# Sums of squares packed over 128 partitions by DMA, and Newton's steps in one row

**Profile.** One profiled execution on the slowest core, in us unless ns is written; L12 is line 12 of the kernel. 1 busy time (PEld: TensorE's weight loads), 2 busy tenths in 40 slices (PEclk: granted clock), 3 DMA queues, 4 the chain that ended last, 5 costly groups with the idle time before them and its releaser, 6 DMA issues.

```text
span 1342.1 us, 22471 instructions
## 1 busy us (share of the span) xinstructions
PE 1174.7 (88%) x7560; PEld 570.1 (42%) x7560; DVE 731.6 (55%) x1001; ACT 899.0 (67%) x1203; POOL 482.0 (36%) x551
## 2 busy tenths in 40 slices
PE   5889989799997989989899898989989898997765
PEld 1345444344443444444444444444444444444431
DVE  5565555556445556545656546555545555654533
ACT  6778667586865677667677666767676677865340
POOL 1243425243252434415243252533424243342310
PEclk9999999999999999999999899999999999999887
DMA  3417143250623416143251523425142351515320
GB/s 110 111 38 171 37 112 94 72 151 17 157 64 95 112 54 153 32 111 97 73 149 37 139 64 96 110 56 151 32 129 78 92 129 54 145 32 130 83 67 20
DMA packets 78465, 122.68 MB, mean 91 GB/s; under 512 B 7952, under 2 KB 34576, under 8 KB 78352
## 3 DMA queue, kind: packets, MB, share of 16 engines
q1 hardware_dynamic: 77536, 120.36, 34.6%
q10 hardware_dynamic: 816, 0.80, 0.2%
HBM read 111.95 MB, written 9.18 MB: 90 GB/s over the span
## 4 chain that ended last, share of the span: by engine, by line
PE 49%; DVE 19%; DMA 13%; issue 11%; ACT 4%; SPq 2%; POOL 1%; DVEq 1%; ACTq 0%; POOLq 0%
DMA dens<-den_rows 10%; PE work L655 10%; PE score L697 9%; PE work L616 8%; PE work L635 7%; PE work L679 4%; DVE o_sb L877 3%; PE work L646 3%; PE work L640 3%; DVE units L869 2%; PE den_ps L710 2%; DVE newton L839 2%; DMA den_rows<-rden 2%; DVE hid L905 2%; DVE rden L852 2%
## 5 line engine op out<-in xcount | busy, mean ns | idle before, releaser
L482 POOL TENSOR_TENSOR key_sums<-probs 128x512 f32<-128x512 f32 x256 | 358.3, 1421 | 663.1 <-ACT probs L582 660.9
L577 ACT ACTIVATE probs<-score 128x1024 f32<-128x1024 f32 x256 | 263.2, 1037 | 148.7 <-PE score L697 148.7
L697 PE MATMUL score<-units 64*128 64x256 f32 x2048 | 271.6, 407 | 19.2 <-DVE units L869 19.2
L582 ACT ACTIVATE probs<-probs 128x1024 f32<-128x1024 f32 x256 | 259.6, 1080 | 0.2
L655 PE MATMUL work<-probs,v_sb 128*64 128x256 f32 x2048 | 249.3, 385 | 10.6 <-ACT v_sb L541 10.6
L697 PEld LDWEIGHTS score<-units 64*128 64x128 f32 x2048 | 197.6, 197 | 94.9 <-issue 63.4
L897 DVE COPY o_sb<-work 128x512 f32<-128x512 f32 x128 | 88.3, 690 | 257.0 <-PE work L655 257.0
L528 ACT ACTIVATE squares<-work 128x512 f32<-128x512 f32 x256 | 158.0, 617 | 52.2 <-PE work L635 50.8
L655 PEld LDWEIGHTS work<-probs,v_sb 128*64 128x64 f32 x2048 | 135.6, 136 | 125.2 <-issue 53.3
L869 DVE TENSOR_TENSOR units<-raw,norms 128x1024 f32<-128x1024 f32 x128 | 175.5, 1372 | 16.7 <-DMA norms<-norm_rows 11.7
L541 ACT ACTIVATE v_sb<-work 128x512 f32<-128x512 f32 x128 | 76.8, 617 | 112.7 <-PE work L640 112.5
(11 more groups left out here) (90 smaller groups left out, 1145.5 us busy)
## 6 DMA issues: line engine op xcount, KB each, us to landing
norms<-norm_rows SPq DMA_DIRECT2D x256, 256.0 KB, 4.9
dens<-den_rows SPq DMA_DIRECT2D x128, 256.0 KB, 4.5
norm_rows<-rnorm SPq DMA_DIRECT2D x17, 256.0 KB, 2.0
x_in<-in_tokens_dram SPq DMA_DIRECT2D x16, 256.0 KB, 3.2
residual<-in_tokens_dram SPq DMA_DIRECT2D x16, 256.0 KB, 3.0
out_dram<-out_sb SPq DMA_DIRECT2D x16, 256.0 KB, 2.3
probs<-in_Wkv_dram SPq DMA_DIRECT2D x2, 512.0 KB, 7.8
den_rows<-rden SPq DMA_DIRECT2D x64, 8.0 KB
```

The costliest lines, as they stand in the source:

```text
L482: nc.gpsimd.tensor_tensor(key_sums[b][:, s, :, :], tiles[:, :, 0, :], tiles[:, :, 1, :], ALU.add)\
L577: nc.scalar.activation(probs[j % 2][s][:, :], score[:, s, :], ACT.Tanh, scale=1.0 / SOFTCLAMP).then_inc(scores_taken, 1)
L582: nc.scalar.activation(probs[j % 2][s][:, :], probs[j % 2][s][:, :], ACT.Exp, scale=SOFTCLAMP * DH ** -0.5).then_inc(probs_ready, 1)
L697: mm = nc.tensor.matmul(score[:, s, c:c + SEQ], keys, units[j % 2][own, 0, s * SEQ:(s + 1) * SEQ], start=True, stop=True)
```

**Timings so far.**

| what | value |
|---|---|
| time, median of 3 (lowest to highest) | 1348.27 us (1344.35 to 1353.22) |
| the profiled execution's own time / its span | 1345.2 us / 1342.1 us |
| mean granted TensorE clock | 0.968 of full speed |
| PE busy | 1174.7 us, 88% |
| VectorE (DVE) busy | 731.6 us, 55% |
| ScalarE (ACT) busy | 899.0 us, 67% |
| chain of work that ended last, by engine | PE 49%, DVE 19%, DMA 13%, issue 11%, ACT 4% |
| one slot's 16 score matmuls, at 572.94 us / at 587.64 us | 2.00 us / 3.26 us |

**Task.**

```python
x = layernorm(tokens)                       # tokens: 32 sequences x 256 x 128
x = rmsnorm(x) * norm_w
q, k, v = x @ Wq, x @ Wk, x @ Wv            # 16 heads of 64
q = q / max(norm(q), 1e-12) * (q_gamma + 1) * 8     # per token and head
k = k / max(norm(k), 1e-12) * (k_gamma + 1) * 8
sim = tanh(q @ k.T / 50) * 50 * 64 ** -0.5
x1 = tokens + softmax(sim) @ v @ Wo
h = gelu(layernorm(x1) @ binarize(w1).T + b1)       # hidden size 512
out = x1 + h @ binarize(w2).T + b2
```

**Modification.** Newton's steps no longer work on `sumsq` (128x512, each row four times). Four DMAs store the 32 distinct rows to DRAM, a fifth reads them back as 128 partitions of 128 numbers (`packed`), and the eight operations run on 128x128 in one row at slot 6, place 0. Round 0 (the first four pairs of group 0) runs behind `ss` 3 where it ran behind `ss` 1; round 1 runs at slot 0, place 4 of iteration 0. The unit vectors of the next group's first pair move from place 5 to place 4 of slot 7. The selection matrices become overlapping slices of one row.

```diff
     (5, 1): ["ln2_apply"],
-    (5, 5): ["newton0"],
-    (6, 0): ["newton1", "newton2"],
-    (6, 1): ["newton3"],
-    (6, 2): ["newton4", "newton5"],
-    (6, 4): ["newton6"],
+    (6, 0): ["norms"],
 }
-UNITS_AT = (0, 0, 0, 0, 0, 0, 0, 5)
+UNITS_AT = (0, 0, 0, 0, 0, 0, 0, 4)
...
+NORM_ROWS = 2 * QKT
+PACKED = NORM_ROWS * TOK // P
+SUM_SEL, DEN_SEL = 32 + 6, 32 + 7
...
-    return 32 * (t % 4) + 2 * (t // 4) + e
+    return NORM_ROWS // 4 * (t % 4) + 2 * (t // 4) + e
...
-        sum_sel = consts[:, P:P + 128].rearrange("p (i m) -> p i m", i=4)
-        den_sel = consts[:, 2 * P:2 * P + PAIRS * 32].rearrange("p (j m) -> p j m", j=PAIRS)
+        sum_sel = [consts[:, P + 6 - 2 * i:P + 38 - 2 * i] for i in range(4)]
+        den_sel = [consts[:, P + SUM_SEL + 7 - j:P + SUM_SEL + 39 - j] for j in range(PAIRS)]
...
-        rnorm = sb("rnorm", [P, TOK])
-        newton = sb("newton", [P, TOK])
+        packed = sb("packed", [P, PACKED])
+        rnorm = sb("rnorm", [P, PACKED])
+        newton = sb("newton", [P, PACKED])
...
+            def pack_sums(r, parity, last_ss):
+                taken(sp, last_ss)
+                rows = NORM_ROWS // 4
+                for c in range(4):
+                    sp.dma_start(sum_rows[parity, c * rows:(c + 1) * rows, :], sumsq[32 * c:32 * c + rows, :])\
+                        .then_inc(sums_out, 16)
+                sp.wait_ge(sums_out, r * 64 + 64)
+                sp.dma_start(packed[:, :], sum_rows[parity].rearrange("r (b q) -> (r b) q", q=PACKED))\
+                    .then_inc(sums_packed, 16)
...
                 load_x(1)
+                pack_sums(0, 0, first_job("ss", 1))
                 norms_to_dram(0, 0)
                 load_norms(0, 0, 0)
                 load_norms(0, 1, 0)
+                pack_sums(1, 1, first_job("ss", 2))
...
                 if prep:
+                    pack_sums(g + 2, b, job_of(g, "ss", SS_ORDER[-1], prep, fin))
                     norms_to_dram(g + 2, b)
...
-            def norm_guess(r, last_ss):
-                taken(dve, last_ss)
+            def norm_guess(r):
+                dve.wait_ge(sums_packed, r * 16 + 16)
...
+            def inverse_norms(r):
+                norm_guess(r)
+                for step in range(NEWTON_STEPS - 1):
+                    norm_newton(r, step)
...
-                if kind == "ss" and i == SS_ORDER[-1]:
-                    norm_guess(group + 1, job)
...
-                    if (kind, i) == ("ss", 1):
-                        norm_guess(0, first_job(kind, i))
-                        nc.vector.tensor_copy(turning[:, :], sumsq[:, :]).then_inc(early_sums, 1)
-                        dve.wait_ge(early_sums, 1)
-                        for step in range(NEWTON_STEPS - 1):
-                            norm_newton(0, step)
                     if (kind, i) == ("ss", 3):
                         ln1_stats(1)
+                        inverse_norms(0)
                         unit_vectors(0, 0, 0)
...
-                        step = PLACES * j + place - 1
-                        if isinstance(g, int) and g == 0 and 0 <= step < NEWTON_STEPS - 1:
-                            norm_newton(1, step)
+                        if isinstance(g, int) and g == 0 and (j, place) == (0, 4):
+                            inverse_norms(1)
...
-                                norm_newton(g + 2, step)
+                                inverse_norms(g + 2)
```

More of the change, by code:

```diff
@@ L196, in sem @@
             return ctx.enter_context(nc.semaphore(name))
-        consts = sb("consts", [P, P + 4 * 32 + PAIRS * 32 + 2])
+        consts = sb("consts", [P, P + SUM_SEL + DEN_SEL])
         ident = consts[:, 0:P]
-        sum_sel = consts[:, P:P + 128].rearrange("p (i m) -> p i m", i=4)
-        den_sel = consts[:, 2 * P:2 * P + PAIRS * 32].rearrange("p (j m) -> p j m", j=PAIRS)
-        neg_mask = consts[:, 2 * P + PAIRS * 32:2 * P + PAIRS * 32 + 2]
+        sum_sel = [consts[:, P + 6 - 2 * i:P + 38 - 2 * i] for i in range(4)]
+        den_sel = [consts[:, P + SUM_SEL + 7 - j:P + SUM_SEL + 39 - j] for j in range(PAIRS)]
         w_hi = sb("w_hi", [P, 3 * INNER], f16)
@@ L252, in build @@
         den_ps = ctx.enter_context(nc.psum_tensor("den_ps", [P, 2 * SEQ], f32))
-        norm_rows = nc.dram_tensor("norm_rows", (2, P, TOK), f32, kind="Internal").ap()
+        sum_rows = nc.dram_tensor("sum_rows", (2, NORM_ROWS, TOK), f32, kind="Internal").ap()
+        norm_rows = nc.dram_tensor("norm_rows", (2, NORM_ROWS, TOK), f32, kind="Internal").ap()
         den_rows = nc.dram_tensor("den_rows", (2, 2, PAIRS, 2, SEQ), f32, kind="Internal").ap()
@@ L279, in build @@
         rnorm_steps = sem("rnorm_steps")
+        sums_out = sem("sums_out")
+        sums_packed = sem("sums_packed")
         norms_out = sem("norms_out")
@@ L298, in build @@
         powers_ready = sem("powers_ready")
-        early_sums = sem("early_sums")
         x_high = sem("x_high")
@@ L344, in load_residual @@
                 sp.dma_start(residual[:, :, :].rearrange("p (s t) d -> p s t d", s=2), x_g[g]).then_inc(res_loaded, 16)
+            def pack_sums(r, parity, last_ss):
[7 more added lines that the diff above has]
+                    .then_inc(sums_packed, 16)
             def norms_to_dram(r, parity):
                 sp.wait_ge(rnorm_steps, r * NEWTON_STEPS + NEWTON_STEPS)
-                sp.dma_start(norm_rows[parity], rnorm[:, :]).then_inc(norms_out, 16)
+                sp.dma_start(norm_rows[parity].rearrange("r (b q) -> (r b) q", q=PACKED), rnorm[:, :])\
+                    .then_inc(norms_out, 16)
             def load_norms(g, j, parity):
@@ L360, in load_norms @@
                     row = norm_row(2 * j, e)
-                    rows = norm_rows[0 if isinstance(r, int) and r == 0 else parity, row:row + 33:32, :]
+                    rows = norm_rows[0 if isinstance(r, int) and r == 0 else parity, row:row + NORM_ROWS // 4 + 1:NORM_ROWS // 4, :]
                     sp.dma_start(norms[j % 2][e * DH:(e + 1) * DH, :, :], rows.partition_broadcast(DH))\
@@ L645, in job @@
                     for c in range(4):
-                        mm = nc.tensor.matmul(bank[32 * c:32 * c + 32, :], sum_sel[:, i, :],
+                        mm = nc.tensor.matmul(bank[32 * c:32 * c + 32, :], sum_sel[i],
                                               squares[:, rank(4 * i + c, group) % SQUARES, :],
@@ L709, in denominators @@
                         q = 32 * (2 * e + s)
-                        mm = nc.tensor.matmul(den_ps[q:q + 32, 0:SEQ], den_sel[:, j, :], key_sums[j % 2][:, s, e, :],
+                        mm = nc.tensor.matmul(den_ps[q:q + 32, 0:SEQ], den_sel[j], key_sums[j % 2][:, s, e, :],
                                               start=(j == 0), stop=(j == PAIRS - 1))
@@ L816, in ln1_apply @@
                                             ALU.subtract, ALU.mult).then_inc(x_normed, 1)
-            def norm_guess(r, last_ss):
-                taken(dve, last_ss)
+            def norm_guess(r):
+                dve.wait_ge(sums_packed, r * 16 + 16)
                 if not (isinstance(r, int) and r == 0):
                     dve.wait_ge(norms_out, r * 16)
-                nc.vector.tensor_scalar(rnorm[:, :].bitcast(i32), sumsq[:, :].bitcast(i32), -0.5, float(RSQRT_MAGIC),
+                nc.vector.tensor_scalar(rnorm[:, :].bitcast(i32), packed[:, :].bitcast(i32), -0.5, float(RSQRT_MAGIC),
                                         ALU.mult, ALU.add).then_inc(rnorm_steps, 1)
@@ L829, in norm_newton @@
                 y, t = rnorm[:, :], newton[:, :]
-                sums = turning[:, :] if isinstance(r, int) and r == 0 else sumsq[:, :]
                 dve.wait_ge(rnorm_steps, r * NEWTON_STEPS + (step + 1))
@@ L838, in norm_newton @@
                 elif step in (1, 4):
-                    op = nc.vector.tensor_tensor(t, t, sums, ALU.mult)
+                    op = nc.vector.tensor_tensor(t, t, packed[:, :], ALU.mult)
                 elif step == 5:
@@ L891, in take @@
                     floor = (NORM_FLOOR * WSCALE) ** 2
+                    if i == 0 and not (isinstance(group, int) and group == 0):
+                        dve.wait_ge(sums_out, group * 64 + 64)
+                    if i == 3 and isinstance(group, int) and group == 0:
+                        dve.wait_ge(sums_out, 64)
                     if i == 0:
@@ L1011, in constants @@
     import numpy as np
-    s32 = np.zeros((P, P + 128 + PAIRS * 32 + 2), np.float32)
+    s32 = np.zeros((P, P + SUM_SEL + DEN_SEL), np.float32)
     s32[:, 0:P] = np.eye(P)
[L1015 to L1023, removed]
+    for e in range(2):
+        s32[e * DH:(e + 1) * DH, P:P + SUM_SEL] = (np.arange(SUM_SEL) - 6) % 8 == e
+    s32[:, P + SUM_SEL:] = np.arange(DEN_SEL) % 8 == 7
     return s32
```

**Forecast.** The prediction took VectorE's take of the fourth hidden tile, for which GELU waits, as the bound. It summed 5.6 + 8 - 3 to about 10 us gained, hedged to 7: 1341 us, range 1322 to 1364 us.

**After the run.** New time over old: 1.020, so slower.

The changed kernel takes 1376.12 us (median of 4 runs, 1372.22 to 1379.98) against 1349.51 us for the kernel before in the same measurement: ratio 1.020, 95% interval 1.015 to 1.025. It is slower by about 27 us, where 7 us less were forecast.

A forecast was written before the change was run, and what follows sets the result against it.

The forecast's parts named there:

- What bounds the place: Slot 6: GELU idles until VectorE takes the fourth hidden tile, 111.1 us over 16 groups; slot 7's jobs queue behind GELU.
- The sum as a whole: Slots 5 and 6: from last sums at 561.9 us, VectorE's fourth take would end at 573.5 us, 0.7 us early.
- the 0.4 us that were to be gained in each iteration: Slot 6: earlier fourth take, 0.7 us in the group shown, counted as 0.4 us in each of 14 groups, 5.6 us.
- The packing, 5.5 us estimated: After the last sums: 1.4 us for four issues, 2.0 us for landing, 2.0 us for the read, until 567.4 us.
- The eight chained operations, 2.4 us estimated: VectorE's row after the packing: eight operations on a quarter of the columns, 0.3 us each, until 569.8 us.
- Four takes of hidden tiles and one of values, 3.7 us: VectorE's takes behind the row in slot 6, 3.7 us, ending at 573.5 us.
- Unit vectors one place earlier, 8 us gained: Slot 7: they end before the last feed-forward take; 1.2 us gained where scores wait for them, 7 times, about 8 us.
- The first group's 3 us: First group: norms come after the third sums instead of the second; VectorE's wait, which ended at 38.24 us, ends 3 us later.
- The strongest way to the other side: Newton's row delays first hidden takes 3 us, TensorE stands, matmuls slow: 1.3 us plus 0.7 us packing, 14 groups, 1368 us.

**Why the prediction was wrong.**

The main cause of the result: the change gathered Newton's steps into one row on VectorE, ahead of its takes of the four hidden tiles (the moves of four finished PSUM banks to SBUF, the last of which GELU waits for). TensorE, which had stood idle 2.9 us there in three pieces, now stands 3.75 to 4.67 us in one, and the granted clock behind it falls in all 14 iterations, to 0.56 over 3.8 us in the group shown. The slower matmuls delay the third and fourth tile, GELU and the next slot. Filling that stand with 28 unneeded matmuls kept the clock full and brought 1376.1 us down to 1353.3 us: 23 of the 27 us lost by the medians, 18 by the ratios to the kernel before. The Trainium skill ("TensorE: Matmul & The Clock Gate", section "What's actually happening") says that a clock gate halves the array's 2.4 GHz to 1.2 GHz when the engine has been idle; the trace agrees, with f16 matmuls of 128x512 at 0.61 to 0.63 us from the third behind the stand on, and 0.38 to 0.39 us before it.

Under the clock lies the place of the row. With the same row moved behind the fourth take the kernel took 1297.4 us, 79 us less, without a stand and at full clock. That is 56 us below the kernel with the filled stand, so the clock is about a quarter of what the place costs, by the difference of these two runs.

Point by point:

- What bounds the place (GELU waits for the fourth hidden tile): right. Its wait rose by 19.6 us with the change, and fell by 78 us, with the time falling by 79 us, when the row stood behind that tile.
- The sum as a whole put the end of the fourth take 11.6 us behind the last sums. It was 12.3 us before and 13.7 us after, on average over 14 iterations. So the 0.4 us that were to be gained in each iteration became 1.4 us lost. The next three points are its terms.
- The packing, 5.5 us estimated: it took 4.3 us in the group shown and 4.75 us on average. VectorE's wait for it was 24.1 us in 15 rounds, 1.6 us each where 1.4 were counted. Right in size. Its wait still makes the stand longer: with the packing's DMAs and its wait left out (the later groups' norms are then not computed from their own sums), the kernel took 1343.3 us, the stand was 2.76 us in most iterations, and the clock fell in seven of 14. As the wait and the clock overlap, the 33 us of that kernel and the 23 us of the filled stand do not add up.
- The eight chained operations, 2.4 us estimated: mis-sized in this place. Alone they take 2.5 us, as with the row moved; here 4.4 us. Their busy time was 66.8 us over 17 rounds against 40.5 us with the row moved, 26 us, which is 1.9 us in each of 14 iterations. All 30 slow ones, two in each of the 15 rounds, stood beside GpSimd's key sums of 1.3 us each. The Trainium skill ("SBUF — State Buffer", section "SBUF: two separate sides") says that a VectorE operation with two SBUF inputs and a GpSimd operation that reads SBUF exclude each other on a shared port pair for the whole instruction; the trace agrees, with 1.25 and 1.23 us beside GpSimd and 0.29 us without it. This is the largest miss among the terms, and as long as nearly half of the stand. No run took it out of the changed kernel, so what it alone cost is open.
- "Four takes of hidden tiles and one of values, 3.7 us", laid end to end behind the row: this is the step that failed. It priced TensorE's matmuls between the takes, and all that follow, at full clock: the sum has no term for the clock behind the stand that the row makes. The takes lasted 4.65 us on average, with holes in which VectorE waited for TensorE (0.70 us in the group shown, 1.08 us in others). With the stand filled they lasted 3.56 us, so the 3.7 us were right for a full clock.
- Unit vectors one place earlier, 8 us gained: no gain shows. With them back at their place the kernel took 1375.6 us. The scores waited 10.1 us less for them, but the division waited 9.3 us more for the broadcast denominators: the end of a wait was priced, not the next thing that binds.
- The first group's 3 us: right for the wait it names. Its unit vectors start at 41.17 us against 38.24. The first GELU starts 2.7 us later, of which 1.0 us is its own longer wait, so 1.7 us are left by then.
- The strongest way to the other side was the mechanism that came: a stand as long as that at the loop's end, and slower matmuls behind it. A slowdown of over 1% was given a chance of 0.27, and this way 1368 us. Its own terms, 1.3 and 0.7 us in each of 14 groups, make 28 us, which from 1348.3 us is 1376 us; that this meets the measured time is partly luck, as the 0.7 us stood for a slower packing, which did not come, and VectorE's slow operations took its place. The trace of before had the warning already, in a stand of 3.20 us followed by scores at 3.26 us instead of 2.00; the sum should have carried the price.

With the clock's fall taken away, the kernel stands 0.7% (0.4% to 1.0%) above the one before. GELU's wait is then the same as before (112.5 against 111.1 us). By the traces the first GELU starts 1.5 us later and each period is 0.42 us longer; no run shows what these 0.42 us are.

**What to carry to other kernels.**

When work is gathered on an engine that feeds another, lay out the fed engine's idle time and ask for its longest piece, not only its sum: three waits of 0.5 to 1.7 us cost TensorE its full clock in three of 14 iterations, one of 3.75 us or more in all 14. Put the gathered row behind the last take that someone waits for: here the same eight operations cost 27 us ahead of four takes and gained 50 us behind them. And count an earlier start as a gain only after naming the wait that will bind next.

**What the runs showed of the hardware.**

- VectorE's 128x128 f32 operations, 0.29 us alone, lasted 1.23 to 1.38 us, two in a row, where GpSimd's key sums ran. In seven of 15 rounds the first slow one was the int32 operation with one input, at 0.79 to 1.34 us instead of 0.21 to 0.23. Dependent f32 steps in a row start 0.33 us apart otherwise.
- Unneeded work can shorten a kernel: 28 f16 matmuls of 128x256 took 3.23 us of standing time, kept the clock of the stretch behind it full, and in 14 iterations saved 18 to 23 us.
- In a stand of 5.74 us the granted clock was 0.76 within the stand and 0.51 in the 4.6 us behind it; behind one of 3.81 us it was full within the stand and 0.56 behind it.
- The clock's fall is not a matter of the longest stand alone: behind stands of 2.76 us it fell in seven of 12 iterations, and behind three stands of 0.68, 0.50 and 1.68 us, with short matmuls between them, in three of 14.
- Four stores of 16 KB from 8 partitions each were issued in 1.28 us, and the read of 64 KB behind them landed 1.8 us after its issue; with all waits the round trip took 4.3 us.
